# Shared experts' gate-times-up products cut into pieces or moved to other steps, in the two FFN phases of a macaron block

### What does this kernel compute?

```python
def _L0_ffn_ref(x, router_w, gate_up_w, down_w, shared_gate_w, shared_up_w, shared_down_w):
    logits = jnp.einsum('btc,ec->bte', x, router_w)
    top_vals, top_idx = jax.lax.top_k(logits, TOP_K)          # 2 of 16 experts
    gates = jax.nn.sigmoid(top_vals)
    ...
    moe = jnp.einsum('ne,nec->nc', w_full, out_all).reshape(Bb, Tt, C)
    sg = jnp.einsum('btc,sc->bts', x, shared_gate_w)          # SHARED_DIM = 256
    su = jnp.einsum('btc,sc->bts', x, shared_up_w)
    shared = jnp.einsum('bts,cs->btc', jax.nn.silu(sg) * su, shared_down_w)
    return moe + shared
x = L0_attn_x                                                 # (4, 1024, 128) float32
x = x + 0.5 * _L0_ffn_ref(_layernorm(x), ...)
x = x + _L0_attn_ref(_layernorm(x), ...)                      # linear attention and a second mixture of experts
x = x + 0.5 * _L0_ffn_ref(_layernorm(x), ...)
```

### What was edited?

In the first FFN the eight products of 128 x 1024 become 32 pieces of 128 x 256, two before the first step's work and then one at the end of every step, in the same order; the semaphore counts pieces, and those who wait for a product of old wait for four of them. In the third phase the products stay whole, but four of the seven are made ahead of the loop, and three at the end of step 2, behind the first pair's work.

```diff
+PIECES, UNIT_PIECE = 4, BATCH * P // 2
...
@@ ffn_experts, TensorE
-                        pe.wait_ge(shared_ready, j + 1)
+                        pe.wait_ge(piece_done, PIECES * (j + 1))
@@ ffn_experts, VectorE
-                if shared and i % 4 == 1 and i // 4 < SEQ_TILES:
-                    if i == 1:
-                        vec.wait_ge(units.kept, UNITS - RANK_UNITS)
-                    both = [part[:, i // 4 * 2:i // 4 * 2 + 2, :] for part in shared]
-                    nc.vector.tensor_tensor(both[0], both[0], both[1], ALU.mult).then_inc(shared_ready, 1)
+                for n in ((0, 1) if i == 0 else (i + 1,)):
+                    if shared and n < PIECES * SEQ_TILES:
+                        unit, part_of = divmod(n, PIECES // 2)
+                        if part_of == 0 and unit == RANK_UNITS:
+                            vec.wait_ge(units.kept, UNITS - RANK_UNITS)
+                        cols = slice(part_of * UNIT_PIECE, (part_of + 1) * UNIT_PIECE)
+                        both = [part[:, unit, cols] for part in shared]
+                        nc.vector.tensor_tensor(both[0], both[0], both[1], ALU.mult).then_inc(piece_done, 1)
@@ ffn_experts, SyncE
-                    sp.wait_ge(shared_ready, q // 4 + 1)
+                    sp.wait_ge(piece_done, PIECES * (q // 4 + 1))
@@ ffn_scatter, VectorE
+            def share(j):
+                both = [part[:, 2 * j:2 * j + 2, :] for part in shared]
+                nc.vector.tensor_tensor(both[0], both[0], both[1], ALU.mult).then_inc(shared_ready, 1)
+
+            for j in range(1, 5):
+                share(j)
             for i in range(PAIRS + 2):
                 if i == 2:
                     copy_turned(0)
...
                 if 1 <= i - 2 < PAIRS:
                     copy_turned(i - 2)
 
-                if i % 4 == 1 and 1 <= i // 4 < SEQ_TILES:
-                    both = [part[:, i // 4 * 2:i // 4 * 2 + 2, :] for part in shared]
-                    nc.vector.tensor_tensor(both[0], both[0], both[1], ALU.mult).then_inc(shared_ready, 1)
+                if i == 2:
+                    for j in range(5, SEQ_TILES):
+                        share(j)
```

More of the change, by code:

```diff
@@ L855, in ffn_experts @@
             s.sem(n) for n in ("hid_turned", "hid_copied", "out_done", "out_copied"))
-        shared_ready, shared_done, x_updated = s.sem("shared_ready"), s.sem("shared_done"), s.sem("x_updated")
+        piece_done, shared_done, x_updated = s.sem("piece_done"), s.sem("shared_done"), s.sem("x_updated")
         units = SharedUnits(s, *shared, banks=(ht_ps, out_ps)) if shared else None
```

### What does the profiler show before the change?

The page is one execution under the profiler, slowest core; times in us unless marked ns, Lnnn a source line. Parts: engine busy times, 40 slices in busy tenths (PEclk is TensorE's granted clock), DMA queues, the critical chain, the costliest instruction groups (busy, mean ns, idle before and its releaser), DMA issues. The chain is left out here.

```text
span 719.7 us, 11109 instructions
## 1 busy us (share of the span) xinstructions
PE 537.8 (75%) x2977; PEld 406.7 (57%) x2977; DVE 383.2 (53%) x1191; ACT 297.3 (41%) x758; POOL 412.9 (57%) x432
## 2 busy tenths in 40 slices
PE   3989889896146889998579987767767869999800
PEld 3834678784034677777356654555333448888600
DVE  5774434443226899875833332248874426655505
ACT  4745434443034467664013442213554325555400
POOL 5213777772777877110157777635777617777750
PEclk9999999999555999999689999877688999999955
DMA  8260445553111111024412112152111423333229
GB/s 229 75 194 20 109 127 159 159 143 103 40 44 45 44 49 45 15 85 129 98 33 52 53 48 53 44 194 87 50 52 53 112 63 101 103 108 102 78 68 319
DMA packets 69221, 66.28 MB, mean 92 GB/s; under 512 B 14405, under 2 KB 56522, under 8 KB 69162
## 3 DMA queue, kind: packets, MB, share of 16 engines
q1 hardware_dynamic: 56442, 40.99, 19.8%
q0 software_dynamic: 11712, 24.12, 11.8%
q10 hardware_dynamic: 1008, 0.47, 0.3%
HBM read 36.71 MB, written 28.82 MB: 91 GB/s over the span
## 5 line engine op out<-in xcount | busy, mean ns | idle before, releaser
L2055 POOL DMA_INDIRECT ffn_pairs<-ffn_out,ffn_target x79 | 79.8, 1010 | 41.5 <-ACT ffn_out L2135 20.4
L868 POOL DMA_INDIRECT ffn_rows<-norm_rows,core_gather_id x79 | 79.9, 1012 | 39.1 <-issue 22.5
L316 POOL DMA_INDIRECT attn_back<-ffn_out_rows,core_back_slot x64 | 64.6, 1009 | 30.9 <-issue 18.4
L1772 POOL DMA_INDIRECT expert_rows<-front_norm,front_slot_int x64 | 63.7, 995 | 25.6 <-issue 18.9
L1625 ACT ACTIVATE moe_hid<-moe_hid_ps,core_b 128x320 f32<-128x320 f32 x64 | 33.1, 528 | 51.5 <-PE moe_hid_ps L1603 51.0
L1533 POOL DMA_INDIRECT moe_rows<-moe_rows,core_gather_id x40 | 38.6, 966 | 24.9 <-POOLq L642 13.0
L965 DVE TENSOR_TENSOR ffn_hid<-ffn_gate,ffn_gu_ps 128x256 f32<-128x256 f32 (+1 forms) x40 | 16.7, 418 | 67.5 <-ACT ffn_gate L946 67.3
L1543 POOL DMA_INDIRECT moe_pairs<-moe_out,core_scatter_id x40 | 39.8, 995 | 15.4 <-issue 11.3
L2158 DVE TENSOR_TENSOR ffn_hid<-ffn_gate,ffn_gu_ps 128x256 f32<-128x256 f32 (+1 forms) x40 | 16.7, 418 | 55.3 <-ACT ffn_gate L2126 55.3
L896 PE MATMUL ffn_gu_ps<-core_gate_up,ffn_rows_t 128*128 x158 | 41.7, 387 | 0.0
L2081 PE MATMUL ffn_gu_ps<-core_gate_up,ffn_rows_t 128*128 x158 | 41.0, 382 | 0.3 <-ACT ffn_rows_t L2119 0.3
(11 more groups left out here) (302 smaller groups left out, 1414.7 us busy)
## 6 DMA issues: line engine op xcount, KB each, us to landing
phase_rows<-expert_rows SPq DMA_DIRECT2D x77, 65.0 KB
ffn_out_rows<-ffn_out SPq DMA_DIRECT2D x39, 128.0 KB
core_moe_w<-in_w SPq DMA_DIRECT2D x8, 512.0 KB
moe_pairs<-core_zero SPq DMA_DIRECT2D x4, 1024.0 KB, 5.6
mixture_pair<-moe_pairs SPq DMA_DIRECT2D x8, 512.0 KB, 4.2
core_x<-in_x SPq DMA_DIRECT2D x8, 256.0 KB, 5.3
norm_rows<-front_norm SPq DMA_DIRECT2D x8, 256.0 KB, 2.0
core_gate_up<-in_gate_up SPq DMA_DIRECT2D x1, 2048.0 KB, 8.4
```

What stands on the lines that cost most here:

```text
L316: pool.indirect_dma_start(out=self.got[j % self.depth][:, k, b, :], out_offset=None, in_=self.rows, in_offset=bass.IndirectOffsetOnAxis(ap ...
L868: pool.indirect_dma_start(out=rows[i % ring][:, h, :], out_offset=None, in_=core.norm_rows, in_offset=bass.IndirectOffsetOnAxis(ap=core.ga ...
L1772: pool.indirect_dma_start(out=core.expert_rows, out_offset=bass.IndirectOffsetOnAxis(ap=slot_int[:, j, g:g + 1], axis=0), in_=norm[j % rin ...
L2055: pool.indirect_dma_start(out=core.ffn_pairs, out_offset=bass.IndirectOffsetOnAxis(ap=target[:, n:n + 1], axis=0), in_=out[q % deep][:, h, ...
```

### How long did it take before?

| | |
|---|---|
| time, median of 3 runs | 716.12 us (715.94 to 717.33) |
| profiled execution | 721.51 us, its span 719.7 us |
| mean granted TensorE clock in it | 0.884 of full |
| busy share: PE / VectorE (DVE) / ScalarE (ACT) / GpSimd (POOL) | 75% / 53% / 41% / 57% |
| first FFN's gathers (line 868) | first starts at 63.8 us, last at 166.6 us |
| third phase's scatters (line 2055) | first starts at 589.6 us, last at 694.6 us |

### What was predicted before the run?

The prediction took GpSimd's indirect DMAs to bound both FFNs, with TensorE close behind. It summed 716.1 - 2.9 (first FFN) - 3.7 (third phase) = 709.5 us, range 706 to 713.5.

### Faster or slower?

Change in run time: -0.81%.

The kernel after takes 709.95 us (median of 5 runs, 709.69 to 712.62) against 716.12 us (5 runs, 715.94 to 717.33); the ratio is 0.9919, 95% interval 0.9896 to 0.9942, so 0.8% faster. The profiled execution has a span of 707.9 us. (The profiled execution of the kernel before was itself 5.4 us above that kernel's median, so the two spans differ by more than the two times.)

What follows compares the result with a forecast made beforehand.

Steps and rivals of the forecast that it cites:

- What bounds the kernel there: Both FFNs: GpSimd's indirect DMAs set the pace, 79.9 and 79.8 us inside 103 and 105 us; TensorE slightly faster, waits.
- The stretched instructions cost 5.3 and 4.1 us: Both FFNs: GpSimd instructions beside VectorE's products run longer than their medians, costing 5.3 us (gathers) and 4.1 us (scatters).
- its 0.26 us: First FFN: of the 5.3 us of stretching, 0.26 us belongs to the first gather alone.
- First FFN, gain 2.9 us: First FFN: cutting the products into pieces leaves a smaller stretching cost and gains 2.9 us.
- thirty pieces cost about 2.1 us: First FFN loop: each piece, estimated at 0.42 us, costs about 0.07 us on average; thirty cost about 2.1 us.
- the sum for the eight whole products: First FFN before: d*d/2.5 against a 1.25 us GpSimd cycle, 0.59 us per 1.22 us product, 4.8 us for eight.
- The way to be slower, pieces locked onto the gathers' starts: First FFN: pieces cost up to 0.42 us in each of thirty steps, 3.9 us more, 720 us; chance of slower 0.07.
- Third phase, gain 3.7 us: Third phase: moving the products recovers 4.1 us of stretching, less a 0.4 us charge, gaining 3.7 us.
- The four products at the head: Third phase: four products, 4.9 us, fit in VectorE's 15.89 us idle time just ahead, while GpSimd is still idle.
- The charge of 0.4 us for the other three: Third phase: three products, 3.6 us, overrun a 2.75 us gap and may hold the first scatter; charged 0.4 us.
- The sum: Whole kernel: 716.1 us less gains of 2.9 and 3.7 us gives 709.5 us; chance of faster 0.87.
- attention could absorb some: Attention, between the two FFNs: it could absorb some of the gain; no size given.

Runs made afterwards that it cites:

- The parts alone: Two kernels, each the kernel before with one part of the change: first FFN's pieces, 714.45 us, ratio 0.9957; third phase's moved products, 714.47 us, ratio 0.9960.

### Why was the prediction right?

The main cause: VectorE's whole products, fp32 tensor_tensor operations of 1.22 us with both inputs in SBUF, held up the GpSimd indirect DMAs that started under them, in two stretches where GpSimd sets the pace. With each product replaced by two bn_stats, operations with one SBUF input that together took 1.28 us, in the same place, the 79 gathers shrank from 79.9 to 74.8 us and the 79 scatters from 79.8 to 75.7 us, and the kernel took 0.9908 of its time (0.9870 to 0.9946); the change itself reached 75.4 and 76.2 us and 0.9919. So the length of time that VectorE is busy in a step is not the cause; what it reads is. Nor is it what VectorE writes: its multiply with one input in PSUM, of the same 128x256 and 0.42 us as a piece, left a gather that started under it at 0.95 us. TensorE's mean granted clock in the two stretches, mostly at the higher of its two levels (2.4 GHz) in both kernels, rose from 0.98 to 1.00 and from 0.94 to 0.96 of that level; its busy time there fell by 0.8 and 1.5 us, too little for the 4.7 and 3.5 us by which the stretches became shorter.

Point by point:

- What bounds the kernel there: said to be GpSimd's indirect DMAs, with TensorE a little faster. It held: the stretches from first to last start fell by 4.7 and 3.5 us, as much as the instructions in them (4.5 and 3.6 us), so no other engine took over the pace.
- The stretched instructions cost 5.3 and 4.1 us: held. With the bn_stats the lines gave back 5.1 and 4.1 us, and the first gather kept its 0.26 us. A held gather ends about 0.82 us after the VectorE operation that holds it (a scatter 0.83), which gives 1.99 us where the product began 0.04 us before the gather.
- First FFN, gain 2.9 us: the mechanism was right, the size off. The term "thirty pieces cost about 2.1 us" measured 0.53 us: three gathers were stretched, to 1.17, 1.11 and 1.09 us, from a median of 0.945. The sum took the places of the pieces as random and charged all of the piece that was left at a gather's start. But a gather needs VectorE's operation gone only about 0.13 us after its own start (0.945 - 0.82): with 0.42 - 0.13 = 0.29 us in place of 0.42 the same sum gives 30 x 0.29 x 0.29 / 2.5 = 1.0 us. The rest is where the pieces stood: three ran that far into a gather, where random places would give 30 x 0.29 / 1.25 = 7. Why they stood so was not tested. Corrected in the same way, the sum for the eight whole products gives 3.8 us and no longer 4.8, against the 5.0 measured, so that its fit to the trace before was in part chance.
- The way to be slower, pieces locked onto the gathers' starts: it did not happen. The pieces began anywhere from 0.01 to 1.19 us after the last gather's start, and three of them cost anything.
- Third phase, gain 3.7 us: the scatters gave 3.6 us. The four products at the head were free, as said: VectorE waited 1.58 us for ScalarE behind them. The charge of 0.4 us for the other three measured 0.45: from the first scatter to the second pair's it took 5.05 us instead of 4.60. Three products in a row took 3.49 us, but the scatter slipped in after the second and was held for 0.52 us.
- The sum: 709.5 us said, 709.95 measured. That it came so close is luck: two misses cancelled. The stretched instructions gave back 8.1 us in the traces where 6.6 were forecast, and the time fell by 6.2 us (5.8 by the ratio). The parts alone brought 3.1 and 2.9 us by their ratios, so one does not eat the other. That attention could absorb some, as the prediction feared, does not show: from the last gather to the first scatter the traced kernel took 423.0 us before and 419.9 after. Why the time shows less than the traces stays open: that same part took from 419.0 to 425.2 us over six traces, a spread larger than the 1.9 us in question, the kernel before varied from 714.92 to 721.19 us in the later runs, its traced execution lay 5.4 us above its median, and the gathers took 78.8 us instead of 79.9 in a trace whose first FFN was unchanged; no run told these apart.

The Trainium skill, page "SBUF — State Buffer", section "SBUF: two separate sides", says that VectorE and GpSimd share a pair of ports under an exclusive lock, which a VectorE operation takes in a two-port mode or, against a GpSimd operation that reads SBUF, when it has two SBUF inputs. The traces agree on the second case, as the indirect DMAs here take their row numbers from SBUF: 2.05 us for a gather under an operation with two SBUF inputs, 0.94 under a bn_stats. The same section has whichever side came first hold the pair for its whole instruction; here a product that began 0.18 us into a gather of 0.95 us took its usual 1.22 us.

### What carries over to other kernels?

Where GpSimd's indirect DMAs set the pace, look at the longest duration of their line beside its median; if they differ, look in the timeline for the VectorE operation that began just before the long ones, and at whether both its inputs lie in SBUF. Cutting such an operation into four, one right behind the other, gave 0.9929 of the time (0.9903 to 0.9955) without a new place in the order, and two operations with one SBUF input, together as long, held nothing up. A stretch in which GpSimd is idle can take whole operations: here four of them at the head of the third phase, in time that VectorE would have spent waiting, held up no indirect DMA.

### What did the runs show of the hardware?

- In these traces an indirect DMA on GpSimd was held only near its start. With a VectorE operation that began before it and had two SBUF inputs, in the FFNs it ended about 0.82 us (a scatter 0.83) after that operation's end if more than about 0.13 us of the operation was left; products that began 0.13 to 0.77 us into one left it at 0.94 to 0.96 us; with a piece that began 0.01 us after it, it took its usual 0.94 us, and the VectorE piece took 0.45 us instead of 0.41.
- Between two VectorE operations that run back to back without idle time GpSimd got its turn: of four pieces over 1.42 us it waited for one, and of three products over 3.49 us it was let in after the second.
- Four pieces of 0.42 us each took 1.42 us in a row, 0.2 us more than one whole product of 1.22 us.
